# First attention: factors in two fp32r parts instead of three bf16 parts, two heads above one another in the TensorE array

**Trace summary.** How to read it: one execution, slowest core, us unless ns; L and a number is a source line. 1 busy time by engine, 2 the same in 40 slices (tenths; PEclk the granted TensorE clock), 3 DMA queues, 4 the chain that set the end, 5 groups by cost and what they waited for, 6 DMA issues and landing times. The chain is left out here.

```text
span 1646.3 us, 33169 instructions; the slowest of 8 cores (1613.1 to 1646.3 us)
## 1 busy us (share of the span) xinstructions
PE 1455.5 (88%) x9953; PEld 869.7 (53%) x9953; DVE 1184.7 (72%) x2224; ACT 989.7 (60%) x1984; POOL 465.1 (28%) x482
## 2 busy tenths in 40 slices
PE   3999988479999999999996899559999999999968
PEld 2777756034434333333324455347888888886412
DVE  3777756479989998887713344338999999999734
ACT  3555566036656656767771323228999999999430
POOL 4878821610010000000003232234443444440202
PEclk9999989569999999999996766759999999999658
DMA  5000017952330000000000000000000000000000
GB/s 68 13 2 3 2 52 131 213 109 52 79 82 2 2 1 1 2 1 1 1 2 16 1 6 7 14 11 1 1 1 1 1 1 1 1 1 1 0 1 11
DMA packets 42623, 37.02 MB, mean 22 GB/s; under 512 B 33345, under 2 KB 37956, under 8 KB 42389
## 3 DMA queue, kind: packets, MB, share of 16 engines
q1 hardware_dynamic: 39526, 28.23, 8.8%
q0 software_dynamic: 2608, 6.67, 2.0%
q10 hardware_dynamic: 320, 0.00, 0.0%
HBM read 21.67 MB, written 13.22 MB: 21 GB/s over the span
## 5 line engine op out<-in xcount | busy, mean ns | idle before, releaser
L999 DVE TENSOR_REDUCE t_mx<-t_ps 128x1 f32<-128x454 f32 (+1 forms) x721 | 421.9, 631 | 84.8 <-PE t_ps L811 67.3
L1121 ACT ACTIVATE rows<-t_ps 128x832 f32<-128x832 f32 (+7 forms) x550 | 335.0, 655 | 151.1 <-PE t_ps L830 145.6
L1659 DVE TENSOR_REDUCE nmx_all<-c_ps 128x1 f32<-128x912 f32 (+3 forms) x416 | 379.9, 975 | 30.4 <-PE c_ps L1578 28.5
L1747 ACT ACTIVATE c_ps<-c_ps,nmx_all 128x912 f32<-128x912 f32 (+3 forms) x416 | 372.5, 901 | 32.2 <-DVE nmx_all L1659 30.7
L1578 PE MATMUL c_ps<-c_stackq,c_stackk 128*128 128x456 f32 (+2 forms) x1456 | 358.9, 385 | 10.9 <-DVE c_stackk L1652 6.3
L1578 PEld LDWEIGHTS c_ps<-c_stackq,c_stackk 128*128 128x128 f32 (+1 forms) x1456 | 252.8, 188 | 83.0 <-issue 61.1
L811 PE MATMUL t_ps<-Ks,Qs 96*128 96x454 bf16 (+1 forms) x700 | 252.9, 374 | 37.6 <-DVE t_mx L999 20.9
L830 PE MATMUL t_ps<-Qs,Ks 99*128 99x416 bf16 (+7 forms) x1100 | 230.9, 293 | 8.4 <-ACT rows L1121 5.3
L842 PE MATMUL t_ps<-rows,V 128*17 128x416 f32 (+6 forms) x2200 | 193.2, 422 | 0.5 <-ACT rows L1121 0.3
L811 PEld LDWEIGHTS t_ps<-Ks,Qs 96*128 96x128 bf16 x700 | 65.5, 98 | 175.2 <-issue 159.1
L830 PEld LDWEIGHTS t_ps<-Qs,Ks 99*128 99x128 bf16 (+1 forms) x1100 | 97.0, 101 | 113.2 <-issue 69.1
(11 more groups left out here) (255 smaller groups left out, 1788.0 us busy)
## 6 DMA issues: line engine op xcount, KB each, us to landing
Ks<-k_parts SPq DMA_DIRECT2D x18, 396.0 KB, 13.7
k_parts<-XH SPq DMA_DIRECT2D x9, 288.0 KB
h_rows<-rows SPq DMA_DIRECT2D x2, 896.0 KB, 8.5
v_rows<-V SPq DMA_DIRECT2D x2, 850.0 KB, 32.2
h_rows<-rows SPq DMA_DIRECT2D x2, 768.0 KB
Qs<-q_parts SPq DMA_DIRECT2D x6, 208.0 KB, 7.0
XH<-in_x SPq DMA_DIRECT2D x3, 378.0 KB, 6.5
XH<-in_x SPq DMA_DIRECT2D x3, 351.0 KB, 13.8
```

What stands on the lines that cost most here:

```text
L999: dve.tensor_reduce(mx[:, t % 2, h, k:k + 1], pb[:, 5 + n % RING, 0:min(KU, N - k * KU)], AX.X, ALU.max, negate=True).then_inc(mu_free, 1)
L1121: act.activation(prob[0:m, s % 2, 2 * pair:2 * pair + 2, 0:w], scored[:, :, 0:w], ACT.Exp).then_inc(p_full, 1)
L1659: dve.tensor_reduce(nmx_all[0:w, G, n:n + 1], block_of(w, n % UT), AX.XY if len(places(n % UT)) == 2 else AX.X, ALU.max, negate=True).then ...
L1747: act.activation(scores, scores, ACT.Exp, bias=nmx_all[0:w, G, n:n + 1], accum_out=es_all[0:w, G, n:n + 1]).then_inc(exp_done, 1)
```

**Old kernel.**

- time, median of 3: 1644.12 us (1638.21 to 1644.52)
- the profiled execution, its own time: 1647.96 us
- its span (slowest of 8 cores): 1646.3 us
- busy: PE, PEld, DVE, ACT, POOL: 1455.5, 869.7, 1184.7, 989.7, 465.1 us
- L999 maxima on VectorE: 721 reductions, 421.9 us
- L1121 Exp on ScalarE: 550, 335.0 us
- L811, L830, L842 matmuls: 252.9, 230.9, 193.2 us
- first unit, first step, last Exp of the stage: 301.0, 342.1, 869.7 us

**Computes.**

```python
h = tok(x)                                   # windowed attention over 56x56 pictures, 64 channels
h = concat([h, txt], axis=1)                 # 3168 tokens of 64 channels
# the stage that is changed: attention with 4 heads of 16 channels, over all 3168 tokens
q, k, v = layernorm(h) @ W_qkv.T + b_qkv
attn = softmax(einsum('bhnd,bhmd->bhnm', q, k) * 16 ** -0.5)
h = h + (einsum('bhnm,bhmd->bhnd', attn, v) @ W_proj.T + b_proj)
h = h + moe_ffn(layernorm(h))                # 6 experts, top 2
h = h + attn_8_heads(layernorm(h))
h = h + gated_ffn(layernorm(h))
```

**Patch.** Keys and queries are split into two fp32r parts (four bytes each), both made on VectorE. Each head takes 3 x 16 product rows and 2 rows for the maximum, 50 rows; heads 0 and 2 lie on rows 0 to 49 and heads 1 and 3 on rows 64 to 113. The two heads of a pair are issued behind one another at tile positions (0, 0) and (64, 0), into different PSUM banks, so a packed chunk has one pair of banks for both pairs. Units alternate between the two halves. The row tensor of the second picture moves from `Ks` to `G`.

```diff
-ROWS = 6 * D0
-M0 = ROWS
+ROWS = 3 * D0 + 2
+M0 = 2 * D0
-PARTS = ((0, 0), (0, 1), (1, 0), (1, 1), (0, 2), (2, 0))
+PARTS = ((0, 0, 0), (D0, 0, 1), (M0 + 2, 1, 0))
...
-            Ks = part("Ks", [P, NS, G0, N], BF16)
+            Ks = part("Ks", [P, NS, 2, N])
-            Qs = part("Qs", [P, G0, QA], BF16)
+            Qs = part("Qs", [P, 2, QA])
...
                 def scores(c, s, pair):
-                    if g:
-                        pe.wait_ge(p_full, g * 2 + pair - 1)
-                    for h in (2 * pair, 2 * pair + 1):
-                        dst = pb[0:m, pair, h % 2 * 256:h % 2 * 256 + w] if c < PACKED else pb[0:m, h, 0:w]
-                        last = pe.matmul(dst, K[0:M0 + 3, h, key_col(s):key_col(s) + m], Qs[0:M0 + 3, h, col:col + w],
-                                         start=True, stop=True)
+                    wait(pe, p_full, g * 2 + pair - (g > PACKED * NT))
+                    for u in range(2):
+                        lane = u * C
+                        last = pe.matmul(pb[0:m, u + (c >= PACKED) * 2 * pair, 0:w],
+                                         K[lane:lane + ROWS, pair, key_col(s):key_col(s) + m].bitcast(F32R),
+                                         Qs[lane:lane + ROWS, pair, col:col + w].bitcast(F32R),
+                                         start=True, stop=True, tile_position=(lane, 0))
...
                 # units, of a full tile and of a tile of 32 rows (t in LEFT)
-                        pe.matmul(pb[:, bank, 0:k1 - k0], Qs[0:ROWS, h, t * P:(t + 1) * P], K[0:ROWS, h, k0:k1],
-                                  start=True, stop=True).then_inc(mu_full, 1)
+                        h, u, k = head_of(j)
+                        lane, k0, k1 = u * C, k * KU, min((k + 1) * KU, N)
+                        pe.matmul(pb[:, bank, 0:k1 - k0], Qs[lane:lane + ROWS, h, t * P:(t + 1) * P].bitcast(F32R),
+                                  K[lane:lane + ROWS, h, k0:k1].bitcast(F32R),
+                                  start=True, stop=True, tile_position=(lane, 0)).then_inc(mu_full, 1)
...
                                 last = pe.matmul(pb[LEFT_ROWS * h:LEFT_ROWS * (h + 1), bank, 0:k1 - k0],
-                                                 Qs[0:ROWS, h, t * P:t * P + LEFT_ROWS], K[0:ROWS, h, k0:k1],
-                                                 start=True, stop=True, tile_position=(0, LEFT_ROWS * h))
+                                                 Qs[lane:lane + ROWS, h // 2, t * P:t * P + LEFT_ROWS], K[lane:lane + ROWS, h // 2, k0:k1],
+                                                 start=True, stop=True, tile_position=(lane, LEFT_ROWS * h))
...
                 # VectorE: keys, in place of remainder and third_part (first and second part were ScalarE's)
+                def first_part(i):
+                    dve.wait_ge(k_done, i + 1)
+                    dve.tensor_scalar(kparts_of(k)[:, 0, t0 * P:t0 * P + w].bitcast(F32R), pb[:, KEY[i % 2], 0:w], bk[:, 0:1], None,
+                                      ALU.add).then_inc(k0_ready, 1)
+                def second_part(i):
+                    dve.wait_ge(k0_ready, i + 1)
+                    dve.scalar_tensor_tensor(kparts_of(k)[:, 1, t0 * P:t0 * P + w].bitcast(F32R), pb[:, KEY[i % 2], 0:w], bk[:, 0:1],
+                                             kparts_of(k)[:, 0, t0 * P:t0 * P + w], ALU.add, ALU.subtract).then_inc(k1_ready, 1)
...
                 # the row of maxima: three steps of splitting instead of five, two copies instead of one
-                        dve.tensor_copy(Qs[M0:M0 + 3, :, t * P:t * P + each],
-                                        pb[M0:M0 + 3, 5 + n % RING, 0:G0 * each].rearrange("p (h n) -> p h n", h=G0)).then_inc(mu_free, 1)
+                        for u in range(2):
+                            lane = M0 + u * C
+                            last = dve.tensor_copy(Qs[lane:lane + 2, :, t * P:t * P + each].bitcast(F32R), maxima_rows(t, u, 5 + n % RING))
+                        last.then_inc(mu_free, 1)
```

More of the change, by code:

```diff
@@ L341, in _ @@
                 act.wait_ge(one_set, 1)
-                act.activation(Kones[:, 1], one[ROWS:P].to_broadcast([P - ROWS, G0 * N]), ACT.Copy)
+                for lane in (M0, C + M0):
+                    act.activation(Ks[lane:lane + 2, 1].rearrange("p h n -> p (h n)").bitcast(F32R), one[lane:lane + 2].to_broadcast([2, 2 * N]), ACT.Copy)
                 act.wait_ge(first_in, 16 * FIRST)
@@ L534, in phase_t @@
         q_stacked = [sem(f"q_stacked{p}") for p in range(len(TILES))]
-        qt_done, xq_ready, q_done, q0_ready, qrest_ready, q1_ready, q2_ready = (
-            sem(n) for n in ("qt_done", "xq_ready", "q_done", "q0_ready", "qrest_ready", "q1_ready", "q2_ready"))
+        qt_done, xq_ready, q_done, q0_ready, q1_ready = (
+            sem(n) for n in ("qt_done", "xq_ready", "q_done", "q0_ready", "q1_ready"))
         later_in = sem("later_in")
@@ L606, in phase_t @@
         rest_at = {sent[step + 2]: g for g, step in LATE.items()}
-        third_at = {sent[step + 4]: g for g, step in LATE.items()}
         def rows_gone(eng, k):
             eng.wait_ge(rows_out[0], 16 * (k + 1))
-            eng.wait_ge(rows_out[1], 16 * (k + 1))
+            eng.wait_ge(rows_out[1], 32 * (k + 1))
         def keys_gone(eng, k):
@@ L628, in queries_stack @@
             cols = slice(col0[p], col0[p + 1])
-            src = q_parts[:, :, cols].rearrange("a (h d) n -> a d h n", h=G0)
-            for r, pair in enumerate(PARTS):
-                eng.dma_start(Qs[r * D0:(r + 1) * D0, :, cols], src[pair[0]]).then_inc(q_stacked[p], 16)
+            src = q_parts[:, :, cols].rearrange("a (h u d) n -> a u d h n", u=2, d=D0)
+            for u in range(2):
+                for row, part, _ in PARTS:
+                    eng.dma_start(Qs[u * C + row:u * C + row + D0, :, cols], src[part, u]).then_inc(q_stacked[p], 16)
         with nc.Block() as block:
@@ L636, in rows_to_dram @@
                 def rows_to_dram(k):
-                    flat = flat_rows(k).rearrange("p (v c) -> p v c", v=NV)
-                    for half, (i, v0, v1) in enumerate(((HALF, 0, 4 * HALF), (per, 4 * HALF, NV))):
+                    for half, i, runs in ((0, HALF, ((0, 4 * HALF),)), (1, per, ((4 * HALF, SPLIT), (SPLIT, NV)))):
                         sp.wait_ge(raw_ready, per * k + i)
                         sp.wait_ge(x_ready, per * k + i)
-                        wait(sp, rows_out[half], 16 * k)
-                        sp.dma_start(rows_of(k)[:, v0:v1, :], flat[:, v0:v1, :]).then_inc(rows_out[half], 16)
+                        wait(sp, rows_out[half], (16, 32)[half] * k)
+                        for v0, v1 in runs:
+                            sp.dma_start(rows_of(k)[:, v0:v1, :].rearrange("p v (a c) -> p v a c", a=2), rows_k(k, v0, v1)).then_inc(rows_out[half], 16)
                 def keys_out(k):
-                    dst = parts_of(k).rearrange("(a p) n -> p a n", a=3)
+                    dst = parts_of(k).rearrange("(a p) n -> p a n", a=2)
                     if k:
@@ L656, in keys_stack @@
                         keys_gone(sp, k)
[L657 to L662, removed]
+                    src = parts_of(k).rearrange("(a h u d) n -> a u d h n", a=2, u=2, d=D0)
+                    for u in range(2):
+                        for row, _, part in PARTS:
+                            sp.dma_start(Ks[u * C + row:u * C + row + D0, ORDER[k]], src[part, u]).then_inc(k_stacked[k], 16)
                 rows_to_dram(0)
@@ L689, in _ @@
                     sp.wait_ge(done, SPREAD)
-                sp.wait_ge(v_out, 32)
+                sp.wait_ge(v_out, 48)
             @block.gpsimd
             def _(pool):
+                for lane in (M0, C + M0):
+                    pool.memset(Qs[lane:lane + 2], 0.0).then_inc(ones_ready, 1)
                 for p, src in enumerate((h_rows[0], h_rows[1][0:P * NV], h_rows[1], h_rows[1])):
@@ L697, in _ @@
                         rows_gone(pool, p)
+                    if p == 1:
+                        pool.wait_ge(bw_done, 2 * per)
                     for t in range(col0[p] // P, col0[p + 1] // P):
@@ L703, in _ @@
                         queries_stack(pool, 0)
[L705 to L709, removed]
+                        for lane in (M0, C + M0):
+                            pool.memset(Ks[lane:lane + 2, ORDER[-1]], 1.0).then_inc(ones_ready, 1)
+                pool.wait_ge(ones_ready, 4)
+                pool.wait_ge(v_out, 48)
                 pool.wait_ge(pv_done, len(WIDTHS[0]) * NT)
-                for h in range(G0):
-                    pool.indirect_dma_start(Ks[0:ROWS, SLOT[0], h, :], None, k_parts[1], bass.IndirectOffsetOnAxis(
+                for h in range(2):
+                    pool.indirect_dma_start(Ks[0:C + ROWS, SLOT[0], h, :], None, k_parts[1], bass.IndirectOffsetOnAxis(
                         ap=k_row_of[:, h:h + 1], axis=0)).then_inc(kv_in, 16)
@@ L747, in keys_values @@
                     pe.wait_ge(xt_ready, i + 1)
```

(83 more changed lines are left out.)

160 lines of the change are left out of this document (69 added, 91 removed).

**Predicted.** The attention was taken as bound by VectorE and TensorE in turn. Savings of 20 us (wide chunks 15, splits 5) against 11 us of costs gave -9 us: 1635 us predicted, range 1608 to 1664 us.

**After the run.** Change in run time: +6.4%.

The kernel after takes 1758.49 us (median of 4, 1736.12 to 1766.21) against 1641.16 us (1636.77 to 1644.52) before: the ratio is 1.064, 95% interval 1.053 to 1.075. It is slower by about 6%. The medians take in every execution, but each ratio and interval in this document goes by undisturbed ones alone (here 1755.07 and 1736.12 us of the four after), so a ratio can differ a little from the quotient of the medians.

What follows compares the result with a forecast made beforehand.

Steps and rivals of the forecast that it cites:

- Packed chunks: the scores of a pair wait for the Exp of the pair before, 5 to 8 us over 50 steps: In the two packed chunks, waiting for the previous pair's Exp, of about 0.36 us, would cost some 5 to 8 us.
- All terms at full clock: Score matmuls in the attention were priced at 2.4 GHz, 416 columns in 0.173 us; no term for a lower clock.
- Plain fp32 matmuls for the 32-row tiles and the maxima, and second copies on VectorE, about 4 us: Plain fp32 matmuls for 32-row tiles and maxima, plus second copies on VectorE, would cost about 4 us more.
- Wide chunks, 15 us saved: Wide chunks: side-by-side heads, held by their weight loads, save 0.2 to 0.3 us a step at w 416, 15 us overall.
- The shorter splits before the attention, 5 us: Before the attention, a shorter chain of splits, without hand-over to ScalarE and with fewer trailing iterations, would save 5 us.
- Nothing where a chunk is 256 wide: In attention steps where w is 256, side-by-side heads would save nothing.
- The strongest way to be slower: Halves don't overlap, 1,100 score loads exposed at 0.04 us each, plus packed serialization: 1665 us likely, 1690 worst; slower: 0.27.

**Why the prediction was wrong.**

The prediction was 1635 us, with a range of 1608 to 1664 us; measured were 1758.49 us against 1641.16 us before.

The main cause of the measured outcome is TensorE's clock: in the first two to five of the eleven chunks of the attention it stayed at 1.2 GHz, where it had been back at 2.4 GHz within about 20 us of the first step. Two parts of the change do that, each shown alone on the kernel before: the single-buffered packed chunks (1703.5 us against 1646.6, the clock at half until they ended) and matmuls of 50 rows (2010.8 us against 1646.6, the clock at half to the end of the attention). In the kernel after itself the 50 rows lie in pairs on both halves of the array. There giving the double buffer back brought 36 to 45 us, and running the scores over rows 0 to 113 at once as well brought the clock back 40 to 85 us after the first step on seven cores of eight. How much of the 117 us is the clock alone no run isolates.

- *"Packed chunks: the scores of a pair wait for the Exp of the pair before, 5 to 8 us over 50 steps."* The wait was named rightly and its size was far off: this is the first of the steps that failed. The wait alone costs 57 us in the kernel before, 58 us of it inside the packed chunks of core 1 (132.9 us against 74.8). Taking it out of the kernel after gives 45 us back by the medians (1758.5 to 1713.5), 36 us by the ratios to the kernel before (1.064 and 1.042). I had taken an Exp of 0.36 us and charged 0.1 to 0.16 us a step for it, without saying what hides the rest, and all at full clock; two such waits in each of 50 steps, nothing hidden, would have been 36 us. The timeline of core 1 of the kernel after shows part of a step (start, us; in brackets the idle time before it):

```profile
355.01 0.47 PE L839 MATMUL t_ps<-Qs,Ks 50*128 50x128 f32 x2 [0.15 <-ACT rows L1103]
...
362.06 0.39 ACT L1103 ACTIVATE rows<-t_ps 128x256 f32<-128x256 f32 x1 [1.04 <-PE t_ps L839]
362.55 0.63 DVE L1016 TENSOR_REDUCE t_mx<-t_ps 128x1 f32<-128x454 f32 x1 [0.82 <-PE t_ps L820]
362.59 0.47 PE L839 MATMUL t_ps<-Qs,Ks 50*128 50x128 f32 x2
362.83 0.69 PE L820 MATMUL t_ps<-Ks,Qs 50*128 50x454 f32 x1
363.16 0.38 ACT L1103 ACTIVATE rows<-t_ps 128x256 f32<-128x256 f32 x1 [0.71 <-PE t_ps L839]
363.45 0.63 PE L853 MATMUL t_ps<-rows,V 128*17 128x128 f32 x8
363.63 0.63 DVE L1016 TENSOR_REDUCE t_mx<-t_ps 128x1 f32<-128x454 f32 x1 [0.45 <-PE t_ps L820]
```

  A unit of 454 columns takes 0.69 us where it took 0.36 at full clock, a pair's scores 0.47 where they took 0.28, and VectorE, which was busy for 54.0 of 60 us in these chunks before, waits 0.45 to 0.82 us for each unit. The 25 steps of the second chunk went from 37.1 to 77.2 us. The clock and the wait both have their share. At half clock, with two buffers and 50 rows, the packed chunks of the kernel before took 109.9 us on core 1; against 74.8 at full clock and 132.9 with the wait, that makes some 35 us for the clock and 23 us for the wait, by my estimate. In the kernel after, at half clock either way, taking the wait out made these chunks 30 to 35 us shorter on every core. The reason for one buffer is a rule that the Trainium skill states in "TensorEngine Tiling (Array Packing)", Gotcha 1: different row tiles cannot use one PSUM bank at the same time. No run here broke it; the double-buffered kernel kept to it, with two heads of the same rows in a bank.
- *All terms at full clock.* The sum took durations at 2.4 GHz and had no term for the clock: the second step that failed. With the double buffer given back to the kernel after, 72 us are left above the kernel before (1713.5 against 1641.2), and the clock is still at half for the first 130 to 170 us of the attention. With the scores over 114 rows at once as well it comes back 40 to 85 us after the first step on seven cores of eight. In the kernel before, the same bf16 matmuls cut from 96 and 99 rows to 50 had the clock at 0.50 throughout on core 1. Half the height at the same number of columns was read as free, as it costs no column; there it cost the clock.
- *"Plain fp32 matmuls for the 32-row tiles and the maxima, and second copies on VectorE, about 4 us."* This term was too small as well. Three tiles have 32 queries only; each of their 21 units is four matmuls side by side, in bf16 before and in plain fp32 after. One unit on core 1 of the kernel before, then of the kernel after at half clock:

```profile
397.40 0.38 PE L806 MATMUL t_ps<-Ks,Qs 96*32 96x454 bf16 x4
...
442.32 1.74 PE L813 MATMUL t_ps<-Ks,Qs 50*32 50x454 f32 x8
```

  At full clock the new unit takes 0.97 us. VectorE waited 22.0 to 28.4 us for these units, by core, where it had waited 2.3 to 2.6; no run took them away alone, so what part of it reaches the end is not shown.
- *"Wide chunks, 15 us saved"*, from two heads side by side, held to the rate of their weight loads. The overlap works. At full clock a pair of 416 columns takes 0.39 us at its best where it took 0.52; on core 3 of the kernel before, then of the kernel after (the last line is the window from 600 to 760 us: busy us of PE, PEld, DVE, ACT, POOL):

```profile
702.16 0.52 PE L830 MATMUL t_ps<-Qs,Ks 99*128 99x416 bf16 x2
...
722.48 4.05 DVE L1016 TENSOR_REDUCE t_mx<-t_ps 128x1 f32<-128x444 f32 x7 [0.30 <-PE t_ps L820]
...
723.88 0.21 PEld L839 LDWEIGHTS t_ps<-Qs,Ks 50*128 50x128 f32 x2
724.03 0.39 PE L839 MATMUL t_ps<-Qs,Ks 50*128 50x416 f32 x2
...
724.42 0.21 PEld L839 LDWEIGHTS t_ps<-Qs,Ks 50*128 50x128 f32 x2
724.45 0.50 PE L839 MATMUL t_ps<-Qs,Ks 50*128 50x416 f32 x2
...
600.00:760.00 160.00, 152.09 (x1172) 69.20 (x1175) 148.73 (x295) 103.12 (x144) 0.00 (x0) 1.00 0.01 1
```

  The two loads take 0.21 us together, so loads into the two halves overlap too, which the estimate had denied. Yet the wide chunks became only 4.3 us shorter (231.4 us against 235.7 on core 1), since VectorE is then their limit: it is busy for 148.7 of 160 us where it was 138.9, and seven reductions run there without a break, in 4.05 us. The forecast of 15 us was over three times too much, with VectorE named as next limit but not taken as one.
- *"The shorter splits before the attention, 5 us."* The first step comes 5 to 29 us earlier, by core (10.6 us on core 1), 13.5 us on the mean of the cores. But two kernels with the splits of the kernel before, one with its score matmuls cut to 50 rows and one single-buffered, also start 6 and 8 us earlier than it on that mean. So some 6 us are left for the shorter splits, near the forecast and no more than the scatter between executions.
- *"Nothing where a chunk is 256 wide."* The last two chunks, 256 and 272 wide, take 82.2 us against 75.5. For some 25 of these 82 us the clock was below full again (0.50 from 950 to 960 us on core 1); what part the clock has in it and what the slower loads was not tried.
- *The strongest way to be slower* named the right direction with the wrong mechanism: exposed loads, 1665 us, 1690 at worst. With heads one after the other and the clock up (scores over 114 rows at once, two buffers), core 1 took 490.9 us from chunk 2 on where it took 449.4 before: 41.5 us, near the 44 us priced for 1,100 exposed loads, though the units' loads and the plain fp32 units are in it too. The kernel after has them only in part, since its heads overlap.

On core 1 the sum is 10.6 us gained ahead of the first step, 75.8 lost in the packed chunks, 55.8 in chunks 2 to 4, 4.3 gained in the wide ones and 6.7 lost in the last two, together 123.4 us; the slowest cores of the two profiles lie 107.2 us apart.

What stays open: how the 72 us that are left with the double buffer divide between the height and the rest (two halves against one, fp32r streams at either clock, the plain fp32 units of the 32-row tiles, for which VectorE waited 22.9 to 30.3 us there). The kernel with its scores over 114 rows at once changes the overlap along with the height, so it shows when the clock comes back, not which of the two brings it back nor what the height costs in time. Why fewer rows weigh less for the clock was not tried either.

**What to carry to other kernels.**

A change that makes each matmul smaller (fewer rows, more waits) can take the clock away from everything else on TensorE; look at the granted clock slice by slice before and after, and in a forecast price every term of a stretch at both levels when the clock has just fallen ahead of it, as it had here in the DMA-bound stretch from about 290 us (core 1 of the kernel before, 290 to 295 us: TensorE busy for 0.00 of 5 us, DMA share 1.06, clock 0.50). A wait in the stretch in which the clock has to come back is paid twice: here, put alone into the kernel before, it took 57 us, some 23 for the wait at half clock and the rest for the clock that did not come back. Price small remainders too: 21 units left in plain fp32 held VectorE up for 22 to 28 us. Where array packing gives two heads for the time of one, first ask what engine takes the next place: here VectorE was at 87% already.

**What the runs showed of the hardware.**

- Height counts for the clock. A stream of bf16 matmuls of 96 and 99 rows got full clock within 20 us of its first step; the same stream at 50 rows, with TensorE busy for 100% of the windows shown, stayed at 0.50 for almost 900 us on core 1.
- A burst of twelve fp32 matmuls of 128 rows (7 us) raised the clock from 0.50 to 0.96 in the next 5 us window, and it was at 0.50 in the one after, behind 3 us in which TensorE was busy for 0.72 us in all.
- With 50-row pairs the clock, once up, mostly stayed up in the wide chunks (1.00 from 520 to 820 us on core 3 of the kernel after), and came and went in the others; when it first came back differed by 60 us between cores of one run (480 to 540 us).
- The Trainium skill, "TensorE: Matmul & The Clock Gate", Part 3, says that matmuls in distinct row groups run concurrently. Two fp32r matmuls of 416 columns took 0.39 us together against 0.52 us for two bf16 ones in the whole array, so the trace agrees; their weight loads overlapped as well, 0.21 us for two.
- Four matmuls side by side in four column groups, 454 columns each, took 0.38 us in bf16 at full clock; in plain fp32 the same four took 0.97 us at full clock and 1.74 us at half.
